# A recommender tower on one core: all picks of the next step between a step's two runs of products, three steps that gather an 18th feature, seven tables of step 0 used whole

**Profile.** The page is one execution under the profiler, slowest core; times in us unless marked ns, Lnnn a source line. Parts: engine busy times, 40 slices in busy tenths (PEclk is TensorE's granted clock), DMA queues, the critical chain, the costliest instruction groups (busy, mean ns, idle before and its releaser), DMA issues.

```text
span 389.0 us, 8183 instructions
## 1 busy us (share of the span) xinstructions
PE 376.1 (97%) x3116; PEld 363.9 (94%) x3116; DVE 239.2 (61%) x736; ACT 160.4 (41%) x291; POOL 266.6 (69%) x285
## 2 busy tenths in 40 slices
PE   7799899899999999999999999999999999999987
PEld 6698889889999999999999999999999999999876
DVE  2599994996558562776545862776548663760120
ACT  1255535234453435434443435434443434425522
POOL 6777877777777777777777777777777777760020
DMA  6996358544446363553526363542536354430220
GB/s 167 275 282 157 86 172 233 141 104 122 100 98 134 79 150 84 124 116 97 127 76 145 76 151 77 130 120 85 129 79 146 93 135 93 113 80 16 58 60 1
DMA packets 50395, 45.81 MB, mean 118 GB/s; under 512 B 30603, under 2 KB 42400, under 8 KB 50356
## 3 DMA queue, kind: packets, MB, share of 16 engines
q0 software_dynamic: 8896, 18.22, 19.7%
q1 hardware_dynamic: 28630, 16.12, 15.6%
q10 hardware_dynamic: 12830, 10.95, 12.2%
HBM read 39.27 MB, written 5.98 MB: 116 GB/s over the span
## 4 chain that ended last, share of the span: by engine, by line
PE 87%; DMA 5%; DVE 3%; SPq 2%; issue 1%; ACT 1%; DVEq 0%
PE shared L672 34%; PE prods L760 24%; PE shared L684 10%; PE shared L706 7%; PE turned L744 7%; PE shared L668 3%; DMA products<-in_tbl 3%; DVE onehot L612 2%; PE prods L684 2%; DMA hid<-in_w_pairs 1%; DMA scratch<-products 1%; PE shared L733 1%; SPq L366 1%; SPq L322 1%; SPq L305 1%
## 5 line engine op out<-in xcount | busy, mean ns | idle before, releaser
L348 POOL DMA_INDIRECT rows<-in_tbl,gids x274 | 263.3, 961 | 84.6 <-issue 81.7
L612 DVE TENSOR_SCALAR onehot<-pids,row_id 125x256 fp32r<-125x256 int32 x584 | 182.9, 385 | 90.9 <-PE shared L672 84.8
L672 PE MATMUL shared<-onehot,halves 125*128 125x256 f32 x1184 | 162.1, 290 | 5.6 <-DVE onehot L612 5.5
L672 PEld LDWEIGHTS shared<-onehot,halves 125*128 125x128 f32 x1184 | 147.8, 190 | 8.9 <-ACT features L460 3.7
L760 PEld LDWEIGHTS prods<-features 128*108 128x108 f32 x1024 | 100.1, 175 | 2.4 <-issue 1.0
L760 PE MATMUL prods<-features 128*108 128x108 f32 x1024 | 101.0, 259 | 1.0 <-issue 0.5
L493 ACT COPY products<-prods 108x864 f32<-108x864 f32 x64 | 56.2, 879 | 50.4 <-PE prods L760 50.4
L460 ACT COPY features<-shared 128x256 f32<-128x256 f32 x79 | 29.4, 372 | 114.6 <-PE shared L672 97.8
L684 PE MATMUL shared<-x_half,w_half 128*128 128x256 f32 (+1 forms) x336 | 45.4, 285 | 0.0
L684 PEld LDWEIGHTS shared<-x_half,w_half 128*128 128x128 f32 (+1 forms) x336 | 42.1, 192 | 0.0
L482 ACT COPY features<-turned 128x512 f32<-128x512 f32 (+2 forms) x80 | 40.3, 526 | 4.0 <-issue 2.0
(11 more groups left out here) (42 smaller groups left out, 116.7 us busy)
## 6 DMA issues: line engine op xcount, KB each, us to landing
pids<-in_pick_ids ACTq DMA_DIRECT2D x73, 128.0 KB
scratch<-products SPq DMA_DIRECT2D x62, 91.1 KB
rows<-in_tbl,gids POOLq DMA_INDIRECT x274
x<-scratch SPq DMA_DIRECT2D x46, 52.0 KB
products<-in_tbl SPq DMA_DIRECT2D x5, 448.0 KB
features<-in_tbl SPq DMA_DIRECT2D x3, 448.0 KB
x<-in_bottom_t SPq DMA_DIRECT2D x8, 128.0 KB
x<-scratch SPq DMA_DIRECT2D x46, 6.5 KB
```

The lines of the kernel that those rows point to most:

```text
L348: pool.indirect_dma_start(rows[:, q % ROW_SLOTS, j * DIM:(j + 1) * DIM], None, tables[f][:, :], bass.IndirectOffsetOnAxis(ap=gids[:, s, t ...
L612: nc.vector.tensor_scalar(onehot[0:PICK_PART, w % ONEHOT_RING, :], ids[0:PICK_PART, :], row_id[0:PICK_PART, c:c + 1], None, ALU.is_equal). ...
L672: last = nc.tensor.matmul(dst, halves[0:PICK_PART, n, c, half, :], onehot[0:PICK_PART, (g * PICK_CHUNKS + c) % ONEHOT_RING, :], start=(hal ...
```

**Starting point.**

| | before |
|---|---|
| median of 3 runs | 390.83 us |
| profiled execution, its own time | 390.87 us |
| span of the profiled execution | 389.0 us |
| TensorE matmuls busy | 376.1 us (97%) |
| VectorE busy | 239.2 us (61%) |
| ScalarE busy | 160.4 us (41%) |
| GpSimd busy | 266.6 us (69%) |
| granted TensorE clock | 1.00 |

**Computes.**

```python
e = jnp.stack([tbl_0[ids[:, 0]], ..., tbl_26[ids[:, 26]]], axis=1)      # 2048 x 27 x 128
interactions = jnp.einsum('bfd,bgd->bfg', e, e).reshape(B, 27 * 27)
z = jnp.concatenate([r_bottom_mlp_out, interactions[:, TRIL_IDX]], axis=1)
h = jnp.concatenate([z, r_bottom_mlp_out], axis=1)                      # 607 columns
h = jnp.maximum(h @ W_top1 + b_top1, 0.0)                               # 512
h = jnp.maximum(h @ W_top2 + b_top2, 0.0)                               # 256
y = h @ W_top3                                                          # 1
```

**Change tried.** The order of TensorE and ScalarE changes: in each step from the second on, the first half holds the transposes, layer two and the pair products of the first tile, and the second half holds all ten (or nine) picks of the next step, layer one and the other tile. VectorE's list changes with it: one pick's one-hots, then the split of the layer's input and the weighing, then the other picks' one-hots. Steps 3, 4 and 5 gather the 18th feature instead of step 4 alone. In step 0 seven tables are used whole instead of five, and the order of table loads and splits follows.

```diff
-GATHERED_TOO = range(4, 5)
+GATHERED_TOO = range(3, 6)
...
-AHEAD = 4
+AHEAD = NP
...
-STAGE = [3, 4, 0, 5, 1, 6, 2, 7, 0, 1]
-
-WHOLE = [0, 1, 3, 5, 7]
-SPLIT_ORDER = [n for n in range(NP) if n not in WHOLE] + WHOLE
+STAGE = [3, 4, 5, 6, 0, 1, 0, 2, 7, 0]
+
+
+WHOLE = [0, 1, 2, 3, 5, 7, 8]
+SPLIT_ORDER = [0, 1, 4, 6, 9, 5, 7, 2, 3, 8]
...
-HIGHS_BEHIND = [[2], [0], [4], [1], [6], [3], [8], [9], [5], [7]]
+FIRST_HIGH = 0
+HIGHS_BEHIND = [[1], [2], [4], [3], [6], [5], [9], [7], [8], []]
...
-    p, l1, l2 = p[AHEAD:], h1(s - 1), h2(s - 2)
-    first = p[:1] + a[:1] + p[1:2] + a[1:2] + p[2:3] + a[2:3] + l2[:1] + p[3:4] + a[3:4] + a[4:] + p[4:] + l2[1:]
-    first += prods_of(t)[:2] + y(s - 2) + prods_of(t)[2:]
+    l1, l2 = h1(s - 1), h2(s - 2)
+    first = a[:2] + l2[:1] + a[2:] + l2[1:] + prods_of(t)[:2] + y(s - 2) + prods_of(t)[2:]
     if s < STEPS - 1:
-        return (first + q[:1] + l1[:1] + b[:1] + q[1:2] + l1[1:2] + b[1:2] + q[2:3] + l1[2:3] + b[2:3] + l1[3:]
-                + b[3:] + q[3:] + prods_of(t + 1))
+        return (first + q[:2] + l1[:1] + q[2:3] + b[:2] + q[3:4] + l1[1:2] + q[4:5] + l1[2:3] + b[2:4] + q[5:6]
+                + l1[3:] + q[6:-1] + b[4:] + q[-1:] + prods_of(t + 1))
...
-            for n in WHOLE:
+            for n in SPLIT_ORDER[5:]:
                 low_half(n)
-            make_step_onehots(1, 0, 1)
-            split_w1([0])
-            make_step_onehots(1, 1, AHEAD)
-            split_w1([1])
-            make_step_onehots(1, AHEAD, AHEAD + 1)
-            split_w1([2])
-            make_step_onehots(1, AHEAD + 1, AHEAD + 2)
-            split_w1([3])
+            for c in range(KC1):
+                make_step_onehots(1, 2 * c, 2 * c + 2)
+                split_w1([c])
+            make_step_onehots(1, 2 * KC1, NP)
             for s in range(1, STEPS):
-                make_step_onehots(s, AHEAD + (2 if s == 1 else 0), NP)
+
+                make_step_onehots(s + 1, 0, 1)
                 split_unit(s - 1)
                 if s > 1:
                     weigh(s - 2)
-                make_step_onehots(s + 1, 0, AHEAD)
+                make_step_onehots(s + 1, 1, NP)
```

More of the change, by code:

```diff
@@ L71 @@
 STAGES = 8
-STAGE = [3, 4, 0, 5, 1, 6, 2, 7, 0, 1]
-WHOLE = [0, 1, 3, 5, 7]
-SPLIT_ORDER = [n for n in range(NP) if n not in WHOLE] + WHOLE
+STAGE = [3, 4, 5, 6, 0, 1, 0, 2, 7, 0]
+WHOLE = [0, 1, 2, 3, 5, 7, 8]
+SPLIT_ORDER = [0, 1, 4, 6, 9, 5, 7, 2, 3, 8]
 SPLITS = {n: place + 1 for place, n in enumerate(SPLIT_ORDER)}
-HIGHS_BEHIND = [[2], [0], [4], [1], [6], [3], [8], [9], [5], [7]]
-HIGHS = {n: place + 1 for place, n in enumerate(n for highs in HIGHS_BEHIND for n in highs)}
+FIRST_HIGH = 0
+HIGHS_BEHIND = [[1], [2], [4], [3], [6], [5], [9], [7], [8], []]
+HIGHS = {n: place + 1 for place, n in enumerate([FIRST_HIGH] + sum(HIGHS_BEHIND, []))}
 WARM_UP = 24
@@ L369, in _ @@
             sp.dma_start(gids[:, 0, :], gather_ids[:, 0, :]).then_inc(gids_loaded, 16)
-            for n in range(STAGES):
+            for n in range(NP):
+                here_before = [SPLITS[m] for m in range(n) if STAGE[m] == STAGE[n]]
+                if here_before:
+                    sp.wait_ge(low_ready, max(here_before))
                 load_table(n)
@@ L373, in _ @@
                     sp.dma_start(gids[:, 1:, :], gather_ids[:, 1:, :]).then_inc(later_gids_loaded, 16)
-            for n in range(STAGES, NP):
-                sp.wait_ge(low_ready, max(SPLITS[m] for m in range(n) if STAGE[m] == STAGE[n]))
-                load_table(n)
             wait_splits(sp, in_hid1)
@@ L504, in _ @@
             nc.scalar.copy(row_id[:, :], row_id_i[:, :]).then_inc(consts_ready, 1)
-            for g in range(PIDS_RING):
+            for g in range(2):
+                load_pids(g)
+            high_half(FIRST_HIGH)
+            for g in range(2, PIDS_RING):
                 load_pids(g)
@@ L619, in make_step_onehots @@
                         make_onehots(s, n)
-            for n in range(NP):
+            make_onehots(0, 0)
+            make_onehots(0, 1)
+            low_half(0)
+            make_onehots(0, 2)
+            low_half(1)
+            make_onehots(0, 3)
+            for n in range(4, NP):
                 if n not in WHOLE:
```

**Forecast.** TensorE was taken to bound every step from the third on. 390.8 + 39 (output product's waits) + 5 (step 1) + 4 (step 0) - 3.5 (fewer picks) - 1 (earlier start) = 434; predicted 435 us, range 416 to 455.

**Outcome.** Slower: a run takes 15.1% more time than it did.

The changed kernel takes 449.98 us (median of 4 runs, 447.92 to 451.96) beside 390.87 us of the kernel before: 1.151 times the time, 95% interval 1.148 to 1.155, or 59 us more.

The account below looks back on a forecast made before the run.

Parts of the forecast that it names:

- The main cause: Output product, six steps: TensorE arrives about 9 us in, weighing behind the split allows no start before about 15.5 us.
- The pause: Before the output product: TensorE stands still 6 to 7 us in each of six steps, +39 us.
- The lowered clock: TensorE after such pauses: its clock may fall; no us in the sum, only a range reaching further up.
- a wait for the second pick's one-hots in step 1: Step 1: layer one meets the DRAM round trip and the second pick's one-hots stand behind the split, about +5 us.
- one-hots that VectorE makes slower than TensorE uses them: Step 0: all ten next picks, paced by their one-hots, now precede the second tile's products, about +4 us.
- The gathers' term: Two more steps lose their tenth pick, saving 1.92 us each less two transposes replacing it: -3.5 us.

**Why the prediction was right in direction and mechanism, and where its sum missed.**

Forecast was 435 us (416 to 455); measured was 450 us.

**The main cause was named.** The changed kernel is slower above all because the output product waits for VectorE's weighing (layer two's output times the last layer's weights), which stands behind a split that waits for DRAM. The forecast said that TensorE would come to a step's output product about 9 us into the step and find the weighing not done, because the weighing stands on VectorE's list behind the split of the first layer's input, and that split waits for the last products to go to DRAM and back. The trace of the changed kernel shows exactly this: TensorE is there at 9.0 us, stands for 4.6 to 6.3 us in each of steps 2 to 7 (30.1 us in all), and the chain through that time is store, read, split, weighing. Putting the weighing ahead of the split on VectorE's list, and nothing else, took 43.0 of the 59.1 us away (450.0 to 407.0 us); moving the output product on TensorE instead, past the second pick, took away 34.2. In step 2 of the changed kernel the weighing's input was ready at 143.85, and the weighing began at 150.3, right behind the split. The Trainium skill says that VectorE, like ScalarE and GpSimd, works its queue strictly in order (PSUM — Partial Sum Buffer, Engine vs sequencer instructions); the trace agrees.

**The pause was over-sized.** The forecast took 6 to 7 us, 39 in all, because in the kernel before the split began 12.6 us into the step without having waited. That is only an upper bound for the data, since VectorE was busy with one-hots until then:

```profile
165.16 3.57 DVE L612 TENSOR_SCALAR onehot<-pids,row_id 125x256 fp32r<-125x256 int32 x11 [1.16 <-PE shared L672]
```

In step 2 of the changed kernel it began 10.6 us in, having waited for the data: the store took 5.4 us from first issue to landing where the old step shows 6.5 up to the reads' issue, and the reads 3.9. The term measured 30.1 instead of 39.

**The lowered clock was left out of the sum.** The forecast named it as a risk for the upper end of the range. It happened with each of the six pauses: the granted clock fell to 0.50 by the time that TensorE resumed or within a us of it, and work that takes 3.5 us at 1.00 took 5.3 to 6.5, 16 us more in all. With each pause filled by 4.9 us of transposes that nobody reads, the clock stayed at 1.00 and the kernel took 437.3 us although nothing came earlier. The clock gate that the Trainium skill describes (TensorE: Matmul & The Clock Gate, What's actually happening) has these same two states and follows how busy the array has lately been; the trace agrees, with 1.00 before the pause and 0.50 behind it. This is the step of the forecast that failed most: a mechanism was priced at zero because no middle step of the old trace has a pause.

**Steps 0 and 1 were wrong in their parts.** The forecast gave +5 us to a wait for the second pick's one-hots in step 1; it was 0.7 us. It gave +4 us in step 0 to one-hots that VectorE makes slower than TensorE uses them. That rate shows once the larger cost is gone (seven picks at 2.4 us instead of 1.92, some 3.6 us), but the cost that could be taken away was another one: VectorE stood 8.1 us for the first layer's weights, which are loaded behind the first tile's round trip, and the one-hots of the later picks stood behind their split. TensorE waited 7.5 us and resumed at a clock of 0.50. Putting these splits behind all picks gave 10.2 us back (439.8 us). The sum of the two terms, 9, was close to that by luck.

**The gathers' term was right.** -3.5 us forecast, -3.7 measured with that part alone (387.92 beside 391.66 us).

**The total was helped by luck.** The pause that was taken 9 us too large made up for more than half of the 16 us that the clock cost.

The account of the changed kernel: 30.1 (pauses) + 16 (clock) + 10.2 (weights' splits) - 3.7 (gathers) = 52.6 of 59.1 us. About 2 us more are transposes that wait 0.33 us for ScalarE's copies in each of six steps. The rest lies in steps 0 and 1.

With the weighing ahead of the split and the weights' splits behind step 1's picks, the kernel still took 398.9 us beside 391.7 of the kernel before in the same measurement: 7 us more, or some 11 without the gathers' gain. In its trace step 2 begins at 126.6; before it began at 111.4, and the six picks that now stand ahead of it are 11.5, which leaves 3.6 us for steps 0 and 1. The later steps have about 1.5 us each (0.6 to 1.8): the transposes' wait, and second picks that wait for and are paced by one-hots. The 3.6 us were not taken apart. In step 0 a table used whole takes TensorE 3.5 us and a split one 1.9, and two more are used whole, which may be part of it; seven whole tables in place of five were not run alone, so this is not shown.

**What to carry to other kernels.**

When work is moved out of the time in front of a wait, ask of that wait how late what it waits for comes, and follow it back over the other engines' lists, not over the data alone: here the awaited 0.9 us of weighing needed none of the 13 us of transfers and splitting that stood before it. A wait that costs nothing in the old trace may owe that to the work in front of it, here 11.5 us of picks that the change moved away. And where TensorE comes to stand for some 5 us, add the slow restart to the sum (here 16 us on 30 us of pauses).

**What the runs showed of the hardware.**

With pauses of 4.6 to 7.5 us the clock was at 0.50 when TensorE resumed (once, behind 4.8 us, only within the next us), and the work behind it, a half run of products or picks, ran slower until it rose. The length of the pause alone does not decide: in the kernel with the output product moved past the second pick it fell to 0.50 behind pauses of 2.3 and 1.65 us too (behind the second only after 1.3 us at 1.00), while the kernel before has a pause of 2.7 us in step 0 and stays at 1.00 throughout its profiled execution. Transposes of the identity that nobody reads were enough to hold it: 264 of them made the kernel 12.7 us faster.

The round trip through DRAM of the same 364 KB was faster than the old trace suggested, 9.3 us from the store's first issue to the data read back (138.45 to 147.79). In the old trace its end was hidden behind one-hots on VectorE's list.
